# A GNN layer on one core: the inverse root of the variances on GpSimd from step 6 on, and the match as one VectorE instruction

**Profiler page.** How to read it: one execution, slowest core, us unless ns; L and a number is a source line. 1 busy time by engine, 2 the same in 40 slices (tenths; PEclk the granted TensorE clock), 3 DMA queues, 4 the chain that set the end, 5 groups by cost and what they waited for, 6 DMA issues and landing times.

```text
span 630.7 us, 16166 instructions
## 1 busy us (share of the span) xinstructions
PE 595.4 (94%) x3760; PEld 452.6 (72%) x3760; DVE 590.3 (94%) x2087; ACT 543.1 (86%) x1201; POOL 394.4 (63%) x397
## 2 busy tenths in 40 slices
PE   2988999999999999999999999999999999999982
PEld 1346787787777787787777787787777787787761
DVE  5846999999999999999999999999999999999886
ACT  1588999999989999999989989999989999999752
POOL 6777767657567657666577667666676667662000
PEclk9999999999999999999999999999999999999997
DMA  5555577677577677677577577577577577674342
GB/s 156 189 148 149 145 213 224 178 217 212 173 214 221 176 207 220 183 218 212 169 214 218 168 215 221 173 224 212 171 207 225 171 218 213 181 226 138 98 125 106
DMA packets 92207, 119.03 MB, mean 189 GB/s; under 512 B 20250, under 2 KB 65749, under 8 KB 92168
## 3 DMA queue, kind: packets, MB, share of 16 engines
q1 hardware_dynamic: 64868, 44.03, 25.7%
q10 hardware_dynamic: 14756, 48.66, 21.3%
q0 software_dynamic: 12544, 25.92, 18.0%
HBM read 79.63 MB, written 38.70 MB: 188 GB/s over the span
## 4 chain that ended last, share of the span: by engine, by line
PE 64%; POOL 9%; issue 8%; DMA 8%; DVE 7%; SPq 2%; ACT 2%; DVEq 0%; POOLq 0%; ACTq 0%
PE ps_hid L617 10%; PE ps_upd L629 10%; PE ps_hid L614 9%; POOL ends_in L474 9%; PE ps_e L571 5%; PE ps_t L582 5%; PE ps_upd L631 5%; PE ps_t L559 5%; PE ps_e L535 5%; PE ps_e L539 5%; PE ps_e L536 5%; DVE stats L900 2%; DMA end_idx<-in_ends 2%; SPq L410 2%; DMA ends_in<-in_rows,end_idx 2%
## 5 line engine op out<-in xcount | busy, mean ns | idle before, releaser
L474 POOL DMA_INDIRECT ends_in<-in_rows,end_idx x392 | 393.2, 1003 | 177.3 <-issue 167.1
L706 ACT ACTIVATE ends_norm<-ends_in,minus,rstd 128x128 f32<-128x128 f32 x392 | 160.0, 482 | 4.5 <-DVE minus L1074 4.3
L706 ACT ACTIVATE x_norm<-x_in,minus,rstd 128x128 f32<-128x128 f32 x392 | 155.5, 481 | 0.0
L617 PEld LDWEIGHTS ps_hid<-match,msg_in 113*128 113x128 f32 x784 | 100.4, 191 | 53.0 <-DVE match L927 26.9
L952 DVE SCALAR_TENSOR_TENSOR y_out<-centred,rstd,x_beta 128x128 f32<-128x128 f32 x372 | 109.9, 337 | 0.1
L911 DVE SCALAR_TENSOR_TENSOR centred<-ps_upd,stats,gamma_row 128x128 f32<-128x128 f32 x392 | 106.4, 338 | 0.0
L617 PE MATMUL ps_hid<-match,msg_in 113*128 113x128 f32 x784 | 104.5, 276 | 1.1 <-DVE match L927 1.0
L629 PE MATMUL ps_upd<-w_out,hidden_n 128*128 128x128 f32 x784 | 103.8, 275 | 0.1
L614 PE MATMUL ps_hid<-h_t,w_node 128*128 128x512 f32 x196 | 100.4, 593 | 0.0
L629 PEld LDWEIGHTS ps_upd<-w_out,hidden_n 128*128 128x128 f32 x784 | 95.2, 192 | 0.4 <-DVE centred L911 0.4
L900 DVE BATCH_NORM_STATS2 stats<-ends_in 128x6 f32<-128x256 f32 x196 | 69.7, 416 | 21.0 <-DMA ends_in<-in_rows,end_idx 21.0
(11 more groups left out here) (88 smaller groups left out, 687.9 us busy)
## 6 DMA issues: line engine op xcount, KB each, us to landing
out<-y_out ACTq DMA_DIRECT2D x48, 512.0 KB
x_in<-in_x_steps ACTq DMA_DIRECT2D x44, 512.0 KB
msg_in<-msgs SPq DMA_DIRECT2D x392, 56.4 KB
msgs<-msg SPq DMA_DIRECT2D x49, 258.0 KB, 2.5
ends_in<-in_rows,end_idx POOLq DMA_INDIRECT x392
feat_t<-in_attr SPq DMA_DIRECT2D x25, 128.0 KB
x_in<-in_x_steps SPq DMA_DIRECT2D x5, 512.0 KB
feat_t<-coords SPq DMA_DIRECT2D x98, 2.0 KB
```

The source lines that it names most:

```text
L474: nc.gpsimd.indirect_dma_start(out=dst, out_offset=None, in_=rows, in_offset=bass.IndirectOffsetOnAxis(ap=end_idx[s.slot // 2][:, s.slot % ...
L617: last = nc.tensor.matmul(ps_hid[:, cols(j)], msg_in[k.half][0:WINDOW + 1, j, 0:H], match[k.half][0:WINDOW + 1, j, :], start=False, stop=j ...
L706: return nc.scalar.activation(dst, source, function, bias=minus[was][:, c:c + 1], scale=rstd[was][:, c:c + 1])
```

**Timings so far.**

| What | Value |
|---|---|
| Time, median of 3 runs | 631.16 us (630.92 to 632.28) |
| The profiled execution: its time, its span | 632.49 us, 630.7 us |
| PE, PEld busy | 595.4 us (94%), 452.6 us (72%) |
| DVE busy | 590.3 us (94%) |
| ACT busy | 543.1 us (86%) |
| POOL busy | 394.4 us (63%) |
| Chain that ended last | PE 64%, POOL 9%, issue 8%, DMA 8%, DVE 7% |
| Granted TensorE clock, mean | 0.993 |
| Match (L927) of two iterations in a row begins at | 299.86 us and 311.53 us: 11.67 us apart |

**Computes.**

```python
h = relu(layernorm(x))
edge_input = concat([h[src], h[dst], edge_attr, node_vec[src], node_vec[dst]])   # 25000 x 290
messages   = silu(edge_input @ mW1 + mb1) @ mW2 + mb2
aggregated = segment_sum(messages, dst, 50000)
u   = silu(concat([h, aggregated, node_vec]) @ uW1 + ub1)
upd = u @ uW2 + ub2
y   = h + upd
out = x + (y - mean(y)) * rsqrt(var(y) + 1e-5) * gamma + beta
```

**Modification.** From iteration 6 on, VectorE no longer computes the inverse roots. GpSimd does, in a function `find_root` that it calls behind the eight gathers of the next iteration: one multiply-add (`var`), a wait on its own semaphore, and one `tensor_tensor` with `pow` against a tile of -0.5 (`rstd`). Seven VectorE operations an iteration go; the eighth, `minus`, stays and waits for GpSimd's semaphore `rstd_made` behind the `x` statistics and the two `add_beta` (behind the centring in the last iterations). Where `y` statistics exist, the match of all eight tiles is one instruction that raises its semaphore by two, in place of two instructions of four tiles; in the last ("late") iterations it stays in two. Iterations 0 to 5 keep the old root.

```diff
--- before.py
+++ after.py
@@ -43,6 +43,7 @@
 RING = 4
 EARLY_TILES = 3
 NODE_LAG = 4
+POOL_ROOT_FROM = 6
 N_APART = 3
 BEFORE_FLAG = 1
 MAGIC = 0x5F3759DF
@@ -132,6 +133,17 @@
     def turns_first(self):
 
         return self.mode == WHOLE and isinstance(self.n, int) and self.n == NODE_LAG - 1
+
+    def root_apart(self):
+
+        return self.mode == WHOLE and not (isinstance(self.n, int) and self.n < POOL_ROOT_FROM)
+
+    def past(self):
+
+        phase = self.phase - 1
+        if isinstance(self.n, int):
+            return Iteration(self.mode, phase % RING, self.quarter + phase // RING) if self.n else None
+        return Iteration(self.mode, phase, self.quarter)
 
     def late(self):
 
@@ -241,7 +253,7 @@
 
         NS = 3 * N_TILES
         stats = [sb(f"stats{b}", [P, NS, 3]) for b in range(2)]
-        var = sb("var", [P, NS])
+        var, less_half = sb("var", [P, NS]), sb("less_half", [P, NS])
         guess, root_a, root_e, root_p, root_q, root_r = (
             sb(n, [P, NS]) for n in ("guess", "root_a", "root_e", "root_p", "root_q", "root_r"))
         rstd = [sb(f"rstd{b}", [P, NS]) for b in range(RING)]
@@ -291,7 +303,8 @@
         update_summed, centred_ready, out_ready = sem("update_summed"), sem("centred_ready"), sem("out_ready")
         half_out, scaled = sem("half_out"), sem("scaled")
         ends_stats, x_stats, y_stats = sem("ends_stats"), sem("x_stats"), sem("y_stats")
-        stat_ops, rstd_ready = sem("stat_ops"), sem("rstd_ready")
+        stat_ops, rstd_ready, rstd_made = sem("stat_ops"), sem("rstd_ready"), sem("rstd_made")
+        var_made = sem("var_made")
 
         table_cleared, lone_loaded, lone_equal_ready = sem("table_cleared"), sem("lone_loaded"), sem("lone_equal_ready")
         lone_repeats_ready, lone_row_ready = sem("lone_repeats_ready"), sem("lone_row_ready")
@@ -307,6 +320,12 @@
             return eng.value_load(sorted_near[0:1, 0:1], min_val=0, max_val=1)
 
         N_FOLD, N_WEIGHTS, N_LATE = 6, 5, 2
+        STAT_OPS = 7
+        MEAN, SQUARES = 1, 2
+        BIAS_AT = 32
+        HALF = N_TILES // 2
+        X_AT = 2 * E_TILES
+        Y_AT = X_AT + N_TILES
 
         def run_steps(eng, body, scatter=None, after_first=None):
 
@@ -469,12 +488,34 @@
         @block.gpsimd
         def _(pool):
             nc.gpsimd.memset(zeros[:, :, :], 0.0).then_inc(zeros_made, 1)
+            nc.gpsimd.memset(less_half[:, :], -0.5).then_inc(var_made, 1)
 
             def gather(s, t, side, dst):
                 nc.gpsimd.indirect_dma_start(
                     out=dst, out_offset=None, in_=rows,
                     in_offset=bass.IndirectOffsetOnAxis(ap=end_idx[s.slot // 2][:, s.slot % 2, t, side:side + 1], axis=0),
                 ).then_inc(gathered[s.slot], 16)
+
+            def find_root(it):
+
+                new, nxt, prev = it.edge(0), it.node(3), it.node(-1)
+                if not (new or nxt or prev):
+                    return
+                at = slice(0 if new else X_AT if nxt else Y_AT, Y_AT + N_TILES if prev else Y_AT if nxt else X_AT)
+                b, own_stats = it.phase % RING, stats[it.phase % 2]
+                made = it.stats_before() - POOL_ROOT_FROM
+                if new:
+                    wait_apart(pool, ends_stats, new.n + 1, pool_passed)
+                if nxt:
+                    wait_apart(pool, x_stats, nxt.n + 1, pool_passed)
+                if prev:
+                    wait_apart(pool, y_stats, prev.n + 1, pool_passed)
+                wait_apart(pool, rstd_ready, 2 * it.stats_before(), pool_passed)
+                wait_apart(pool, ends_norm_ready, it.edges_upto(-RING), pool_passed)
+                wait_apart(pool, x_norm_ready, it.nodes_upto(-1), pool_passed)
+                nc.gpsimd.tensor_scalar(var[:, at], own_stats[:, at, SQUARES], 1.0 / H, EPS, ALU.mult, ALU.add).then_inc(var_made, 1)
+                wait_apart(pool, var_made, made + 2, pool_passed)
+                nc.gpsimd.tensor_tensor(rstd[b][:, at], var[:, at], less_half[:, at], ALU.pow).then_inc(rstd_made, 1)
 
             def body(it):
                 new = it.edge(0)
@@ -485,6 +526,9 @@
                     for t in range(E_TILES):
                         gather(new, t, 0, ends_in[new.slot][:, 0, t, :])
                         gather(new, t, 1, ends_in[new.slot][:, 1, t, :])
+                past = it.past()
+                if past and past.root_apart():
+                    find_root(past)
 
             def scatter():
                 pool.wait_ge(table_cleared, 16 * TABLE_STEPS)
...
@@ -913,21 +951,22 @@
                     if j % HALF == HALF - 1:
                         last.then_inc(centred_ready, 1)
 
-                def match_nodes(half):
+                def match_nodes(half, halves=1):
 
                     if not k:
                         return
                     if it.mode == WHOLE:
-                        dve.wait_ge(msg_loaded[k.half][half], 16 * HALF * (k.fills2 + 1))
+                        for h in range(half, half + halves):
+                            dve.wait_ge(msg_loaded[k.half][h], 16 * HALF * (k.fills2 + 1))
                     if half == 0:
                         wait(dve, hidden_n_summed, 2 * k.n - 2)
                         if isinstance(k.n, int) and k.n == 0:
                             dve.wait_ge(iota_loaded, 16)
-                    tiles = slice(half * HALF, (half + 1) * HALF)
+                    tiles = slice(half * HALF, (half + halves) * HALF)
                     V.scalar_tensor_tensor(match[k.half][0:WINDOW, tiles, :], iota[0:WINDOW, tiles, :],
                                            const[0:WINDOW, bass.ds(C_BASE + N_TILES * k.n, 1)],
-                                           msg_in[k.half][0:WINDOW, tiles, H:H + 1].broadcast_to([WINDOW, HALF, P]),
-                                           ALU.add, ALU.is_equal).then_inc(match_ready, 1)
+                                           msg_in[k.half][0:WINDOW, tiles, H:H + 1].broadcast_to([WINDOW, halves * HALF, P]),
+                                           ALU.add, ALU.is_equal).then_inc(match_ready, halves)
 
                 def finish(j):
 
@@ -1012,8 +1051,11 @@
                         y_stat(j)
                         finish(j)
                         finish(j + 1)
-                    match_nodes(0)
-                    match_nodes(1)
+                    if prev:
+                        match_nodes(0, 2)
+                    else:
+                        match_nodes(0)
+                        match_nodes(1)
                     for j in range(N_TILES):
                         centre(j)
                 if nxt and it.begins_nodes():
@@ -1046,32 +1088,41 @@
                 wait(dve, rstd_ready, 2 * it.stats_before())
                 if late:
                     dve.wait_ge(y_stats, prev.n + 1)
-                V.tensor_scalar(var[:, at], own_stats[:, at, SQUARES], 1.0 / H, EPS, ALU.mult, ALU.add).then_inc(stat_ops, 1)
-                between(0)
-                dve.wait_ge(stat_ops, base + 1)
-                V.tensor_scalar(guess[:, at].bitcast(i32), var[:, at].bitcast(i32), -0.5, MAGIC, ALU.mult, ALU.add).then_inc(stat_ops, 1)
-                between(2)
-                dve.wait_ge(stat_ops, base + 2)
-                V.scalar_tensor_tensor(root_a[:, at], guess[:, at], ROOT_SCALE, guess[:, at], ALU.mult, ALU.mult).then_inc(stat_ops, 1)
-                between(4)
-                dve.wait_ge(stat_ops, base + 3)
-                V.tensor_tensor(root_e[:, at], root_a[:, at], var[:, at], ALU.mult).then_inc(stat_ops, 1)
-                between(6)
-                dve.wait_ge(stat_ops, base + 4)
-                V.scalar_tensor_tensor(root_p[:, at], root_e[:, at], ROOT_A[0], root_e[:, at], ALU.add, ALU.mult).then_inc(stat_ops, 1)
-                V.scalar_tensor_tensor(root_q[:, at], root_e[:, at], ROOT_B[0], root_e[:, at], ALU.add, ALU.mult).then_inc(stat_ops, 1)
-                dve.wait_ge(stat_ops, base + 5)
-                V.scalar_tensor_tensor(root_r[:, at], root_p[:, at], ROOT_A[1], guess[:, at], ALU.add, ALU.mult).then_inc(stat_ops, 1)
-                if k and not late:
-                    add_beta(0)
-                dve.wait_ge(stat_ops, base + 7)
-                wait(dve, ends_norm_ready, it.edges_upto(-RING))
-                wait(dve, x_norm_ready, it.nodes_upto(-1))
-                V.scalar_tensor_tensor(rstd[b][:, at], root_q[:, at], ROOT_B[1], root_r[:, at], ALU.add, ALU.mult).then_inc(rstd_ready, 1)
-                if k and not late:
-                    add_beta(1)
-                dve.wait_ge(rstd_ready, 2 * it.stats_before() + 1)
-                V.scalar_tensor_tensor(minus[b][:, at], own_stats[:, at, MEAN], -1.0, rstd[b][:, at], ALU.mult, ALU.mult).then_inc(rstd_ready, 1)
+                if it.root_apart():
+                    for j in range(0, N_TILES, 2):
+                        between(j)
+                    if k and not late:
+                        add_beta(0)
```

(30 more changed lines are left out.)

**Effect.** Change in run time: +32.0%.

| | Time, median | Ratio to before (95% interval) |
|---|---|---|
| Before | 631.04 us | |
| The change | 832.49 us (829.88 to 838.57) | 1.3201 (1.317 to 1.3232) |

What follows compares the result with a forecast made beforehand. It took TensorE and VectorE as both full (49.51 and 48.77 of 50 us). About 1 us less over the steady iterations and 0.5 us in the last ones gave 631.2 - 1.5 = 629.7 us, range 625 to 652 us.

Steps and rivals of the forecast that it cites:

- the strongest way to the other side: GpSimd: multiply-add and power take 1.6 us with waits, its 12.2 us iteration becomes longest, about 652 us; slower chance 0.35.
- Step 1: VectorE: seven root operations fewer free some 0.6 us an iteration, but TensorE is full too; about 1 us less over steady iterations.
- a twentieth: TensorE: the most it can follow of the some 0.6 us an iteration freed on VectorE.
- Step 2: VectorE's match: one piece gives its first half 0.7 us later, but freed VectorE starts it earlier; no cost in steady part.
- Step 3: GpSimd's root: multiply-add, wait and power estimated at 0.9 us, with large doubt.
- Step 4: GpSimd: gathers and their gaps fill 45.4 of 50 us, about 1.1 us an iteration is free; the root just fits.
- GpSimd's free 1.1 us: GpSimd: time an iteration left beside the gathers and the 0.30 us before each, claimed to hold the 0.9 us root.
- strongest rival: GpSimd: root takes 1.6 us, 43 iterations grow by 0.5 us, about 652 us; slower by over 0.2% had chance 0.35.

**Why the prediction was wrong, step by step.**

The prediction was 629.7 us, with 652 us as the strongest way to the other side, by which GpSimd's iteration becomes the longest. The kernel took 832.49 us against 631.04 us.

**The main cause: the power on GpSimd.** One power of 24 columns takes 4.20 us, and GpSimd already had eight gathers in each iteration, of 1.08 us on average in the changed kernel, with 0.30 us ahead of each. With the multiply-add that makes 15.7 us in one queue, where an iteration of the kernel before lasts 11.8 us. The kernel before with nothing added but such a multiply-add and power behind the gathers, whose result no engine waits for, took 793 us, 161 us more: occupancy alone gives four fifths of the 201 us, if it acts alone. The Trainium skill ("GPSIMD Engine Reference", "Engine selection") sends elementwise add, multiply and max on a tile to VectorE, as GpSimd is about twice slower for operations with two inputs. The traces agree that GpSimd is the slower one, with 0.23 us for a multiplication of two tiles of 24 columns against 0.17 us on VectorE in the kernel before. But that is not what costs here: the power of the same tiles took 4.20 us on GpSimd, eighteen times its multiplication, so the operation is what matters.

**Step 1, VectorE's saving is worth little: borne out, with a slip in the sum.** The prediction said that TensorE is as full as VectorE and can follow with little of the 0.6 us freed, "a twentieth", and so gave 1 us. Its own rows give more: 0.49 us of waiting in 50 us are 0.11 us an iteration, about a fifth of 0.6 us, and 5 us over 43 iterations. With the root left out the kernel took 653.09 us, against 658.97 us with the old root, both with the one-piece match: 6 us, 0.14 us an iteration. It also counted seven operations that go, where eight go. The gain with the match in two pieces, which is what was forecast, was not measured by itself.

**Step 2, the one-piece match costs nothing because VectorE gets ahead: wrong.** With the one-piece match as the only change the kernel took 27 us more, and with seven operations fewer on VectorE still 21 us more. VectorE cannot get ahead of data: the one piece needs all eight windows, whose loads SyncE issues one behind the other over 3.8 us at least, and the two pieces needed only the first four to begin. VectorE's wait for the windows grew from 5.4 to 33.1 us, and to 44.6 us where VectorE was freed. A freed engine only reached the same wait sooner. With two pieces that both wait for all eight windows 11 of the 27 us appeared, so the later start is a part of the cause. The other 16 us come only with the one instruction; that the later signal for the first half is what costs them is concluded and not tried.

**Step 3, multiply-add, wait and power take 0.9 us: wrong, they take 4.7 us** (0.29, 0.18 and 4.20 us). This is the term that failed. The estimate had no row behind it but the shortest fill of one column, 0.1 us, which says nothing of a power. The prediction named the mechanism that won, GpSimd's iteration becoming the longest, but gave the three 1.6 us there and 0.5 us more an iteration, and so 652 us. With 4.7 us the same sum is 10.6 + 4.7 = 15.3 us, 3.5 us more than the measured 11.8 us an iteration, and 782 us, near the 793 us of the power that nobody waits for. The term was too small by a factor of five in the forecast and of three in its strongest rival, and the range ended at that rival.

**Step 4, if it fits into GpSimd's free 1.1 us it costs nothing: wrong as well.** With a multiplication in place of the power, 0.23 us and 0.7 us with multiply-add and wait, it fits, and the kernel took 739.14 us, 107 us more than before; 86 us of them remain against the kernel with the one-piece match and no root at all. A free share of an engine's time says how much work it can take, not when. The root of an iteration stands behind the gathers of the next; these waited for index rows that SyncE asks for last in its iteration. The kernel before has that wait too: GpSimd's gathers stood 58.4 us for index rows, in 21 waits. It was harmless, since from the eighth step on the last gather of a step still ended 1.9 to 5.8 us before VectorE took the statistics of its rows, and nothing urgent stood behind it. With the root behind the gathers it closes a loop, as the waits of the kernel with the multiplication suggest: VectorE waits for the root (131.5 us in front of `minus`), ScalarE for VectorE's `minus` (69.2 us), and SyncE for ScalarE (193.2 us, 95.2 us before). With the multiplication kept and that one load of SyncE moved ahead the kernel took 665.99 us, and the gathers waited 1.9 us for index rows and no longer 102.9 us.

**How the parts add.** They do not add: the power alone costs 161 us, the root's hand-over with a multiplication and the one-piece match 107 us, all together 201 us. With the power GpSimd's queue is so full that most of the wait for index rows disappears in it: the gathers' wait is 27.7 us in the changed kernel, where it was 102.9 us with the multiplication. Between powers lie 16.47 us in the changed kernel and 15.69 us where nobody waits for them; these 0.78 us are 32 us in 41 intervals, of the 40 us between the two kernels. Most of them are gaps in front of the first gather of about every second iteration, 0.7 to 2.8 us and not 0.19 us, about 26 us beyond the 0.19 us in all. Another 9 us are waits of the multiply-add for VectorE's statistics. Two powers of the changed kernel, each with the gather that follows it, the first with such a gap and the second without:

```profile
416.01 4.19 POOL L518 TENSOR_TENSOR rstd<-var,less_half 128x24 f32<-128x24 f32 x1 [0.18 <-POOL var L516]
422.91 1.07 POOL L494 DMA_INDIRECT ends_in<-in_rows,end_idx  x1 [2.70 <-issue]
...
433.69 4.20 POOL L518 TENSOR_TENSOR rstd<-var,less_half 128x24 f32<-128x24 f32 x1 [0.18 <-POOL var L516]
438.08 1.07 POOL L494 DMA_INDIRECT ends_in<-in_rows,end_idx  x1 [0.19 <-issue]
```

These rows print the gap as "issue". In the same trace the gap before 422.91 us ends as index rows land, and it is one of 16 such waits of the gathers (total, times):

```profile
  POOL ends_in L494: 27.7, 16
```

The load was not moved with the power in place, so what the changed kernel would gain by it is open.

**What to carry to other kernels.**

Before work moves to an engine with spare time, price the very operation: the power on GpSimd was eighteen times a multiplication of the same size, and if no row has the price, the range must hold such a factor. Then look at what stands ahead of it in that engine's queue and what that waits for; on an engine that runs ahead, an instruction that others wait for can take over delays that were harmless so far. And before two instructions become one, ask whether the first of them could start on half of the data, and whether someone starts on its result.

**What the runs showed of the hardware.**

- The power on GpSimd: 1.64, 2.90 and 4.20 us for 8, 16 and 24 float32 columns on 128 partitions, at 24 columns nearly the same each time in the changed kernel (4.17 to 4.20 us); a multiplication of 24 columns 0.23 us. In the kernel with the index rows asked for earlier 15 of 43 such multiplications took 0.46 to 1.14 us, each of them beside VectorE's addition of `x_beta`, and the others 0.23 to 0.24 us.
- Indirect gathers occupy GpSimd's queue for 0.94 us each at least and 0.30 us ahead of each, and no other instruction of GpSimd stands in those 0.30 us. The Trainium skill ("Perfetto Trace Analysis", "DMA Instruction — SWDGE (GPSIMD)") says that the profiler ends such an instruction when its descriptors are written and not when the data has moved. The runs are in keeping with it: with the unused power beside the old kernel, VectorE stood waiting for the gathered rows and could begin only 2.0 to 3.9 us after the last gather of a step had ended on GpSimd.
- A gather that begins while VectorE makes the match is held: 42 of 43 such gathers of the changed kernel ended 0.81 to 0.89 us after the match had, whenever they had begun, and took up to 2.02 us. One is that of 307.41 us (1.75 us), beside the match of 307.06 us. In the kernel before it was 24 of 29, with up to 1.89 us. What they contend for was not tried. All gathers together took 422.1 us after and 393.2 us before, 29 us more.
- The granted TensorE clock fell as TensorE stood idle more: 0.993 before (94% busy), 0.919 after (80% busy), 0.957 with the multiplication (84%). In the stretch of 310 to 360 us it is 0.93 after and 1.00 before. TensorE has 4% of the chain that ended last in the changed kernel, so a visible share of the 201 us is unlikely; it was not tried.
